# Two routers and an attention reordered: the first router in halves, full-height score matmuls, and an interleaved last stage

## The edit

Three parts. First router: the transposes, logits and choices of tiles 0 to 3 are placed among the last steps of the first attention (`routed_attention_steps`), `choose` and `place` work on four tiles each, and GpSimd's first four scatters wait for the first half's places alone. Second attention: keys of the first head of a pair are copied by GpSimd to a buffer of their own, whose other rows are zero, and then zeroed in the common buffer, so that both score matmuls of a unit cover rows 0 to 127; the division of a group is done one head at a time, at two steps, and the transposes oT stand later in the order. Last stage: X3, xT 3, lT 1, F1, rt1, F2, cum1 and tot1 are interleaved by `last_steps`, with banks given by a table; the weights F are split after the fifth tile instead of ahead of the first, and the bias of F2 is one matmul over 128 rows instead of two over one row.

```diff
+def routed_attention_steps():
+    between = {(5, 1): [("xT", 1, 0), ("xT", 1, 1)], (6, 0): [("xT", 1, 2), ("xT", 1, 3)],
+               (7, 0): [("lT", 0, 0)], (8, 0): [("rt0", 0)]}
+    steps = []
+    for t in range(T + 1):
+        if t < T:
+            steps += [("PT", t, 0), ("PT", t, 1)]
+        steps += between.get((t, 0), [])
+        if t > 0:
+            steps.append(("AV", t - 1))
+        steps += between.get((t, 1), [])
+    return steps + [("xT", 1, 4), ("xT", 1, 5), ("xT", 1, 6), ("cum0", 0), ("tot0", 0), ("xT", 1, 7),
+                    ("lT", 0, 1), ("rt0", 1), ("cum0", 1), ("tot0", 1)]
+F_ORDER = [(0, 0), (1, 0), (0, 1), (1, 1)]
+ROUTED = 2
...
+        if n >= lag and (n - lag) % T == 0 and n >= lag + 2 * T and (n - lag) // T - 2 != 2 * PAIRS - 3:
+            steps.append(("oT", (n - lag) // T - 2))
         if n >= lag:
             steps.append(("O", n - lag))
         if n == 1:
@@ -284,12 +290,31 @@
         group, place = divmod(n - lag, T)
         if group > 0 and place == 2:
             steps.append(("oU", group - 1))
-        if group > 0 and place == 4 and group - 1 != 2 * PAIRS - 3:
+        if group > 0 and place == 3:
+            steps.append(("oN", group - 1))
+        if group == 2 * PAIRS - 1 and place == 4:
             steps.append(("oT", group - 1))
         if n == UNITS + lag - 2:
             steps.append(("oT", 2 * PAIRS - 3))
-    return steps + [("X3", 0), ("oU", 2 * PAIRS - 1), ("X3", 1), ("X3", 2), ("oT", 2 * PAIRS - 1)] + [
-        ("X3", t) for t in range(3, T)]
+    return steps + [("X3", 0), ("oU", 2 * PAIRS - 1), ("oN", 2 * PAIRS - 1), ("X3", 1), ("X3", 2), ("oT", 2 * PAIRS - 1)] + [
+        ("X3", t) for t in range(3, T - 1)] + last_steps()
+def last_steps():
+    steps = [("xT", 3, t) for t in range(TH)] + [("X3", T - 1)]
+    steps += [("xT", 3, t) for t in range(TH, T - 1)] + [("lT", 1, 0), ("xT", 3, T - 1), ("F1", 0, 0), ("lT", 1, 1), ("rt1",)]
+    steps += [("F1", 1, 0), ("F1", 0, 1), ("F1", 1, 1)] + [("F2", t) for t in range(4)] + [("cum1",), ("tot1",)]
+    return steps + [("F2", t) for t in range(4, T)]
...
-            pool.wait_ge(route_ready, 1)
             for t in range(T):
+                pool.wait_ge(route_ready, 1 + t // TH)
...
+            pool.wait_ge(w_split, windex["Lv"] + 1)
+            pool.wait_ge(sq_lo, 4 * PAIRS)
+            pool.memset(f32(lone_keys)[64:128], 0.0).then_inc(keys_zeroed, 1)
+            pool.wait_ge(keys_zeroed, 1)
+            for c in range(PAIRS):
+                finished(pool, "L", c, T - 1, 1)
+                if c >= 2:
+                    finished(pool, "E", 2 * T * (c - 1) - 1)
+                both = slot[3][0:64, c // 2, 2 * (c % 2):2 * (c % 2) + 2, :].rearrange("p a i -> p (a i)")
+                pool.tensor_copy(lone_keys[0:64, c % 2, :], both.bitcast(F32)).then_inc(keys_copied, 1)
+                pool.wait_ge(keys_copied, c + 1)
+                pool.memset(both.bitcast(F32), 0.0).then_inc(keys_alone, 1)
...
-                        r = krows(b, MROWS)
-                        ins = pe.matmul(bank[:, bank_of[step] + b, :], stack(3, c, r, jt * P, (jt + 1) * P),
-                                        stack(2, c, r, ih * HALF, (ih + 1) * HALF), start=True, stop=True)
+                    pe.wait_ge(keys_alone, c + 1)
+                    w, every = slice(jt * P, (jt + 1) * P), slice(0, P)
+                    for b, keys in enumerate((lone_keys[:, c % 2, w], stack(3, c, every, jt * P, (jt + 1) * P))):
+                        ins = pe.matmul(bank[:, bank_of[step] + b, :], keys,
+                                        stack(2, c, every, ih * HALF, (ih + 1) * HALF), start=True, stop=True)
...
-                for v in range(2):
-                    pe.matmul(o, one_fr, b2_fr[v], start=v == 0, stop=False)
...
+                    pe.matmul(o, one_fr, b2_fr, start=True, stop=False)
...
+            def choose(th):
+                w = slice(th * TH, (th + 1) * TH)
+                name = ("rt0", th)
+                finished(dve, *name)
+                dve.tensor_tensor(L[:, w], by_tile(name), sbrow[:, :].unsqueeze(1).to_broadcast([P, TH, EXPERTS]),
+                                  ALU.add).then_inc(evicted[bank_of[name]], 1)
+                emptied(dve, *name)
+                link(dve.tensor_reduce(c_a[:, w], L[:, w], AX, ALU.max))
+                ins = dve.tensor_tensor(X[:, w], L[:, w], over_e(c_a[:, w], EXPERTS), ALU.subtract)
+                if th:
+                    ins.then_inc(logit_ready, 1)
+                link(dve.tensor_tensor(OH[:, w], L[:, w], over_e(c_a[:, w], EXPERTS), ALU.is_equal))
+                link(dve.tensor_tensor(Y[:, w], OH[:, w], over_t(K_REV16, EXPERTS, TH), ALU.mult))
+                link(dve.tensor_reduce(c_b[:, w], Y[:, w], AX, ALU.max))
+                dve.tensor_tensor(OH[:, w], Y[:, w], over_e(c_b[:, w], EXPERTS), ALU.is_equal).then_inc(onehot_ready, 1)
...
+            def place(th):
+                w = slice(th * TH, (th + 1) * TH)
+                tot, cum = ("tot0", th), ("cum0", th)
+                finished(dve, *cum)
+                finished(dve, *tot)
+                dve.wait_ge(onehot_ready, th + 1)
+                if th == 0:
+                    link(dve.memset(Z[:, 0, :], 0.0))
+                last = TH if th == 0 else T - 1
+                for t in range(th * TH + 1, last + 1):
+                    ins = dve.tensor_tensor(Z[:, t, :], by_tile(tot)[:, t - 1 - th * TH, :], Z[:, t - 1, :], ALU.add)
+                    if t < last:
+                        link(ins)
+                ins.then_inc(evicted[bank_of[tot]], 1)
+                emptied(dve, *tot)
+                dve.tensor_tensor(Z[:, w], by_tile(cum), Z[:, w], ALU.add).then_inc(evicted[bank_of[cum]], 1)
+                emptied(dve, *cum)
+                link(dve.tensor_tensor(Z[:, w], Z[:, w], OH[:, w], ALU.mult))
+                link(dve.tensor_reduce(c_d[:, w], Z[:, w], AX, ALU.add))
+                link(dve.tensor_scalar(c_e[:, w], c_b[:, w], -float(CAPR), float(SLOTS), ALU.mult, ALU.add))
+                link(dve.tensor_scalar(c_f[:, w], c_d[:, w], float(CAP), None, ALU.is_lt))
+                link(dve.tensor_scalar(c_g[:, w], c_d[:, w], float(CAP - 1), None, ALU.min))
+                link(dve.tensor_tensor(c_g[:, w], c_g[:, w], c_e[:, w], ALU.add))
+                link(dve.tensor_scalar(c_h[:, w], c_f[:, w], -1.0, 1.0, ALU.mult, ALU.add))
+                link(dve.tensor_tensor(c_d[:, w], c_g[:, w], c_f[:, w], ALU.mult))
+                link(dve.tensor_tensor(c_e[:, w], kst[:, K_TOK + th * TH:K_TOK + (th + 1) * TH], c_h[:, w], ALU.mult))
+                dve.tensor_tensor(idx[:, 0, w], c_d[:, w], c_e[:, w], ALU.add).then_inc(route_ready, 1)
...
+            def normalise_head(g, b):
                 finished(dve, "oU", g)
                 c, ih = g // 2, g % 2
-                for b in range(2):
-                    o = bank[:, b, 0:TH * (HD + 1)].rearrange("p (t m) -> p t m", t=TH)
-                    r = c_a[:, b * TH:(b + 1) * TH]
-                    link(dve.reciprocal(r.unsqueeze(2), o[:, :, HD:HD + 1]))
-                    h = 2 * c + b
-                    ins = dve.tensor_tensor(xn[:, ih * TH:(ih + 1) * TH, h * HD:(h + 1) * HD], o[:, :, 0:HD],
-                                            r.unsqueeze(2).to_broadcast([P, TH, HD]), ALU.mult)
-                    if b == 0:
-                        link(ins)
-                ins.then_inc(evicted[0], 1)
-                emptied(dve, "oU", g)
-                dve.sem_inc(o_ready, 1)
+                o = bank[:, b, 0:TH * (HD + 1)].rearrange("p (t m) -> p t m", t=TH)
+                r = c_a[:, b * TH:(b + 1) * TH]
+                link(dve.reciprocal(r.unsqueeze(2), o[:, :, HD:HD + 1]))
+                h = 2 * c + b
+                ins = dve.tensor_tensor(xn[:, ih * TH:(ih + 1) * TH, h * HD:(h + 1) * HD], o[:, :, 0:HD],
+                                        r.unsqueeze(2).to_broadcast([P, TH, HD]), ALU.mult)
+                if b == 0:
+                    link(ins)
+                else:
+                    ins.then_inc(evicted[0], 1)
+                    emptied(dve, "oU", g)
+                    dve.sem_inc(o_ready, 1)
...
+                if t == 4:
+                    normalise(3, 0, lambda t: xres[:, t, :])
+                    split_weight("F")
...
+                link(dve.memset(f32(b2_fr), 0.0))
+                link(dve.tensor_copy(b2_fr[0:1, :], rowb[0:1, :]))
+                link(dve.tensor_copy(b2_fr[32:33, :], rowb[32:33, :]))
+                dve.tensor_tensor(b2_fr[32:33, :], rowb[32:33, :], f32(b2_fr[32:33, :]), ALU.subtract).then_inc(b2_split, 1)
...
+    par[:, KROWS:, 1, :] = -100.0
```

More of the change, by code:

```diff
@@ L144, in plan_jobs @@
         add("XB", t, bank=t % 6)
[L145 to L158, removed]
+    for step in routed_attention_steps():
+        if step[0] == "PT":
+            add(*step, bank=2 * (step[1] % 2) + step[2])
+        elif step[0] == "AV":
+            add(*step, bank=4 + step[1] % 2)
```

(153 more changed lines are left out.)

188 lines of the change are left out of this document (82 added, 106 removed), and 3 rows, old and new, of the table LAST_BANKS.

## The computation

```python
def _L0_ffn_ref(x, switch_w, switch_b, expert_w, expert_b):     # E = 16, capacity = int(1.2 * N / E)
    logits = xf @ switch_w.T + switch_b
    probs = jax.nn.softmax(logits, axis=-1)
    route_probs = jnp.max(probs, axis=-1)
    routes = jnp.argmax(probs, axis=-1)
    oh = jax.nn.one_hot(routes, E, dtype=jnp.int32)
    pos = jnp.take_along_axis(jnp.cumsum(oh, axis=0), routes[:, None], axis=1)[:, 0] - 1
    keep = pos < capacity
    buf = jnp.zeros((E, capacity, D), dtype=xf.dtype).at[routes, pos].set(xf)
    y = jnp.einsum('ecd,efd->ecf', buf, expert_w) + expert_b[:, None, :]
    gathered = y[routes, jnp.minimum(pos, capacity - 1)]
    out = jnp.where(keep[:, None], gathered, xf) * route_probs[:, None]
...
def _L1_mix_ref(...):                                            # 8 heads, 16 splats per head
    qw, kw = splat_weights(q), splat_weights(k)
    logits = jnp.einsum('bihs,bjhs->bijh', qw, kw) / temp
    attn = jax.nn.softmax(logits, axis=2)
    out = jnp.einsum('bijh,bjhd->bihd', attn, v).reshape(b, t, d)
    return out @ out_w.T
...
def _L1_ffn_ref(hidden_states, router_w, w1, b1, w2, b2):         # E = 64, K = 2, CAP = 512, FFN = 256
    logits = jnp.einsum('th,eh->te', x, router_w)
    probs_full = jax.nn.softmax(logits, axis=-1)
    probs, idx = jax.lax.top_k(probs_full, K)
    ...
    h = jax.nn.gelu(jnp.einsum('nh,fh->nf', buf, w1) + b1, approximate=False)
    y = jnp.einsum('nf,hf->nh', h, w2) + b2
    gate = jnp.where(keep, flat_p[order], 0.0)
```

## Where the time went without the edit

| what | value |
|---|---|
| time, median of 3 runs | 908.46 us (906.35 to 911.83) |
| profiled execution | 909.68 us, span 907.9 us |
| TensorE busy | 803.0 us, 88% of the span |
| VectorE busy | 630.3 us, 69% |
| ScalarE busy | 372.4 us, 41% |
| GpSimd busy | 102.4 us, 11% |
| mean granted TensorE clock | 0.951 |

### Its profile

One profiled execution on the slowest core, in us unless ns is written; L12 is line 12 of the kernel. 1 busy time (PEld: TensorE's weight loads), 2 busy tenths in 40 slices (PEclk: granted clock), 3 DMA queues, 4 the chain that ended last, 5 costly groups with the idle time before them and its releaser, 6 DMA issues. The chain is left out here.

```text
span 907.9 us, 11554 instructions
## 1 busy us (share of the span) xinstructions
PE 803.0 (88%) x4058; PEld 575.9 (63%) x4058; DVE 630.3 (69%) x1207; ACT 372.4 (41%) x557; POOL 102.4 (11%) x76
## 2 busy tenths in 40 slices
PE   5999999999999960895899998998797999999788
PEld 3777888888778840563587777555463445446564
DVE  7667776776749557598853232778867888884976
ACT  2342343332313240475112117756315887884150
POOL 3000000000000005012280004443100000000010
PEclk9989999999999995898599999999898999999999
DMA  5571312210302414996311102000001000000002
GB/s 173 150 250 49 107 56 71 71 36 8 117 1 92 147 65 138 286 373 233 97 66 47 47 22 72 1 1 1 2 2 48 1 1 1 1 0 1 6 1 93
DMA packets 48152, 66.63 MB, mean 73 GB/s; under 512 B 4268, under 2 KB 22460, under 8 KB 48095
## 3 DMA queue, kind: packets, MB, share of 16 engines
q1 hardware_dynamic: 43903, 56.22, 19.4%
q0 software_dynamic: 2384, 6.92, 2.3%
q10 hardware_dynamic: 1808, 2.75, 0.8%
HBM read 56.38 MB, written 9.50 MB: 73 GB/s over the span
## 5 line engine op out<-in xcount | busy, mean ns | idle before, releaser
L879 PE MATMUL bank<-xT,slot 128*128 128x512 f32 (+1 forms) x248 | 105.9, 427 | 5.7 <-DVE xT L1626 5.7
L880 PE MATMUL bank<-xT,slot 128*128 128x512 f32 (+1 forms) x248 | 98.5, 397 | 0.0
L881 PE MATMUL bank<-xT,slot 128*128 128x512 f32 (+1 forms) x248 | 98.2, 396 | 0.0
L1350 ACT ACTIVATE slot<-bank 128x512 fp32r<-128x512 f32 (+3 forms) x60 | 34.2, 586 | 144.3 <-PE bank L1129 56.3
L879 PE MATMUL bank<-slot 128*128 128x512 f32 (+1 forms) x212 | 85.2, 402 | 4.1 <-issue 1.8
L2131 DVE TENSOR_REDUCE key<-bank 128x2 f32<-128x1024 f32 x64 | 75.2, 1218 | 14.5 <-PE bank L1189 14.5
L879 PE MATMUL bank<-slot,xT 128*128 128x512 f32 (+1 forms) x192 | 79.2, 412 | 3.7 <-DVE arena L2194 2.8
L881 PE MATMUL bank<-slot 128*128 128x512 f32 (+1 forms) x212 | 81.9, 386 | 0.0
L880 PE MATMUL bank<-slot 128*128 128x512 f32 (+1 forms) x212 | 81.8, 386 | 0.0
L881 PE MATMUL bank<-slot,xT 128*128 128x512 f32 (+1 forms) x192 | 77.0, 401 | 0.0
L1563 ACT ACTIVATE arena<-bank 128x1024 f32<-128x1024 f32 x64 | 65.7, 1027 | 27.7 <-PE bank L1255 27.6
(11 more groups left out here) (323 smaller groups left out, 1647.5 us busy)
## 6 DMA issues: line engine op xcount, KB each, us to landing
arena<-in_ewT SPq DMA_DIRECT2D x16, 1024.0 KB, 11.5
arena<-in_edge_attr SPq DMA_DIRECT2D x16, 512.0 KB, 4.0
wraw<-in_qkvT SPq DMA_DIRECT2D x3, 1024.0 KB, 5.2
expert_rows<-rows SPq DMA_DIRECT2D x1, 2560.0 KB, 14.0
wraw<-in_L_ffn_expert_b POOLq DMA_DIRECT2D x16, 160.0 KB, 5.8
expert_results<-wraw ACTq DMA_DIRECT2D x16, 160.0 KB, 5.7
xn<-in_x SPq DMA_DIRECT2D x4, 512.0 KB, 6.3
wraw<-in_L_mix_w_qkv SPq DMA_DIRECT2D x2, 1024.0 KB, 7.8
```

Source lines behind the costliest of these rows:

```text
L879: pe.matmul(out, L[1], R[0], start=start, stop=False, **kw)
L880: pe.matmul(out, L[0], R[0], start=False, stop=False, **kw)
L881: return pe.matmul(out, L[0], R[1], start=False, stop=stop, **kw)
L1350: act.activation(h, src, kw.pop("func", ACT.Copy), **kw).then_inc(hi_done, 1)
```

## Expected

TensorE was taken to bound the second attention and most of the last stage, the VectorE and GpSimd chain the first router. Gains of 7 + 7 + 10 = 24 us took 908.5 to 884.5 us, range 877 to 894 us.

## Timing with the edit

The kernel now needs 1.6% less time.

The changed kernel takes 893.5 us (890.69 to 893.81, 4 runs) beside 907.4 us (905.73 to 911.83, 4 runs) for the kernel before: a ratio of 0.9839, 95% interval 0.9818 to 0.9859, so about 14 us or 1.6% less. The profiled execution took 893.64 us, its span is 891.8 us, and its mean granted TensorE clock 0.949.

The account below looks back on a forecast made before the run.

Parts of the forecast that it names:

- First router: 7 us forecast: First router: about 6 us from sending four scatters earlier plus about 1 us from half-size choosing and moved transposes.
- four scatters fewer behind the last place: First router: eight scatters took 12.4 us after all places were known; leaving four there saves about 6 us.
- the 1 us for smaller choices and moved transposes: First router: half-size choosing and transposes moved into the attention give about 1 us more.
- Second attention: 7 us forecast: Second attention: full-height scores remove 0.13 us a unit, 8 us over 64 units, of which 7 counted.
- the strongest way to the other side: Second attention: full-height scores run one after the other, a unit grows about 0.43 us, time 918 us; slower had chance 0.03.
- the multiplication by 64 (less a little): Second attention: 0.13 us saved in each of 64 units, 8 us, counted as 7 since some units wait for other engines.
- Last stage: 10 us forecast: Last stage: filled TensorE idle time, later splitting of F and fewer bias matmuls, against exposed VectorE work: 10 us net.
- The bias was counted as eight matmuls at the usual pace: Last stage: eight bias matmuls at 0.23 us go, 1.8 us.
- The interleaved order was counted by TensorE's idle time: Last stage: interleaving fills most of TensorE's idle time, 8.7 us of the first 30 and 2.0 of the next 35.
- this exposure: Last stage: second router's places, hidden behind F2, and the evictions come to the end on VectorE; inside the 10 us net.

## Looking back

### Why the prediction was right, and where its terms were off

The forecast was 884.5 us in a range of 877 to 894 us, faster by over 0.5% with 0.94. The direction was right, and the measured 893.5 us lies just inside the upper edge, but the gain is 14 us and not 24; that it lies inside at all is in part luck, since one term of the last stage was far too small and another far too large. By the two traces the gain is 4.3 us in the first router, 5.1 us in the second attention and 6.1 us in the last stage. Main causes of the gain: matmuls over few rows were made full-height (3.8 us for the scores, measured by putting the 50-row ones back, and 5.3 us for the bias of the last product, read from its tiles, as no run put it back alone), and four scatters no longer stand behind the last place (5 us, measured by putting them back). Main cause of the shortfall: each sum was worked out on one engine, and the largest miss, in the last stage, is that VectorE became the end. With the place chain of the second router left out (the operations on VectorE that count each token's place in its expert, and the two TensorE products that feed them), the stage from the last score to the end is 7.3 us shorter in the changed kernel (74.1 instead of 81.4 us) and only 2.2 us in the kernel before (85.3 instead of 87.5 us), and 1.9 of these 2.2 us are the two products.

**First router: 7 us forecast, 4.3 measured.** That four scatters fewer behind the last place would be nearly the whole gain was right: with all eight put back behind the second half the kernel took 897.1 us, 5 us more by the ratios, and the stage 6.0 us more. Both terms were too large. The step that failed is the 1 us for smaller choices and moved transposes, which turned into a loss of 1.6 us: the last tile's chain is not shortened by the work that was moved ahead of it. The smaller choices did save 2.4 us behind the logits, but the transposes of the last four tiles' logits start 4.0 us later. TensorE now idles 2.8 us for that tile's normalisation and 1.6 us for its low part, and the logits after these waits run 0.42 us apart and not 0.23, at a granted clock of 0.50. And the four scatters left took 6.8 us, not half of 12.4: scatters take 1.5 to 2.0 us while VectorE runs its large splits of expert weights and just behind them, and 1.0 us else, and three of the four fall into that time. That VectorE's work slows them is only read from the coincidence, in both kernels; no run took it away.

**Second attention: 7 us forecast, 5.1 measured.** The mechanism was right: a pair of 50-row matmuls between 128-row ones cost 0.12 us more than two full ones, and the strongest way to the other side, that full height would make a unit 0.43 us longer, did not occur; the pair takes 0.46 us. With the 50-row scores alone put back, a unit without transposes is at 1.95 us again, and the first to the last score takes 131.5 instead of 127.7 us: full height gives 3.8 us. The failed step is the multiplication by 64 (less a little). In a middle group of 8 units five gain 0.12 to 0.13 us, the four without transposes or waits and the one with the transposes of the group's sums; the unit with the transposes back (oT) stays at 2.4 us (2.41 against 2.38), one stays near 1.95 us, and one now waits about 0.2 us for ScalarE's or VectorE's part, for which the old pace had left room. A group gains 0.5 us from full height, 8 x 0.13 = 1.0 us was counted. The other 1.3 us came with the split division and the moved transposes, which the forecast had not counted at all; which of the two gives them is not shown.

The Trainium skill, page "TensorEngine Tiling (Array Packing)", section "Key Properties", says that changing the tiling mode drains TensorE. This case's traces agree in kind: the gap in front of a 50-row pair is 0.33 us from the start of the matmul before, beside 0.23 us between full ones, and it is gone once all are full; that this gap is such a drain is not shown.

**Last stage: 10 us forecast, 6.1 measured.** Two sizes were wrong in opposite ways.

- The bias was counted as eight matmuls at the usual pace, 1.8 us. In the trace a tile of the expert layer's second product (F2) took 2.26 us before and 1.59 us with one full-height bias matmul, so the one-row pairs cost TensorE 8 x 0.67 = 5.3 us more. With the old order and the new bias, the stretch from the transposes of the router's logits (rt1) to the end was shorter than before by these 5.3 us (31.7 instead of 37.0 us). The prediction took the pace of full matmuls for one-row ones, though the same list in the attention had shown that short ones cost more.
- The interleaved order was counted by TensorE's idle time, 8.7 + 2.0 us. With the old order put back and the new bias kept, TensorE waited 11.2 us in the stage (7.0, 2.8 and 1.4 us) instead of 2.9 us, and the stage took 84.0 instead of 81.4 us: 8 us of waits were worth 2.6 us. In front of rt1 TensorE waits 6.9 us less than in that kernel (2.9 instead of 9.8 us) but also makes a quarter of the expert layer's first product there (12 matmuls, 2.7 us), and rt1 comes 3.8 us earlier; beside the kernel before it comes 1.9 us earlier. Behind rt1 it loses 1.1 us, and the reason is on VectorE: from its copy of the router's logits to its last eviction it takes 28.9 us after the change, with one wait of 2.1 us for a product that now stands behind four tiles of F2, and 27.9 us in the kernel with the old order and the new bias. In the latter the last eviction still waits 0.3 us for TensorE, so the two engines end together there; after the change VectorE alone is the end, and the order can only bring the beginning of its row forward.
- The prediction named this exposure ("come to lie at the end on VectorE") but had it within 10 us net without a sum of its own. From the rows before, the chain from rt1 to the last eviction could have been added up: about 15 us to the gates, 6.5 us for the places, 5.4 us for eight evictions.
- The idle time of TensorE behind the first output tile was not removed but moved. Before, it waited 2.8 us there for VectorE, which was splitting F first. After, VectorE splits F at 836.89 us, and this stands in front of the last evictions and of the normalisation that the fifth transpose waits for. TensorE's and VectorE's timelines after:

```profile
836.89 2.29 DVE L1696 TENSOR_TENSOR slot<-wraw,slot 128x2048 fp32r<-128x2048 f32 x1
...
846.03 2.82 PE L929 MATMUL bank<-kst,xn 128*128 128x128 f32 x12 [2.95 <-DVE xn L1723]
```

```profile
849.08 0.63 PE L922 MATMUL bank<-xT,slot 128*64 128x512 f32 x1
849.50 0.63 PE L923 MATMUL bank<-xT,slot 128*64 128x512 f32 x1
```

A wait of 2.95 us, and then router logits 0.42 us apart, at a granted clock of 0.50, until 851.6 us. In the kernel with the 50-row scores put back, whose last stage is the same, the granted clock was back at 1.00 after 2.7 us and not after 5.6 us, counted from the end of that wait, and the stage took 79.9 and not 81.4 us. What a split of F at another place would give was not tried.

What stays open: the 1.1 us that the stretch between the first router's sorted rows and the second attention was longer in this trace. In the experiments its length lay between 319.9 and 322.6 us, and no part of the change could be tied to it.

### What to carry to other kernels

Idle time of the busiest engine is an upper bound for what a new order can give. Before counting it, add up the longest chain of the other engines from the event that the order brings forward to the last store; here it was 28 us on VectorE, and it made 8 us of TensorE's waits worth 2.6 us.

A matmul over few rows between full ones cost more here than a full one in its place. Read its price as the period of the whole group less the full ones, and try zero rows around it: 0.9 us became 0.2 us for two one-row matmuls folded into one, 0.59 us became 0.46 us for a pair of 50-row ones.

When an order is undone for a test, undo the order of the helper engines too: with ScalarE's and VectorE's steps left at their new places the last stage took 91.0 us, with them put back 84.0 us.

### What the runs showed of the hardware that was not expected

Two one-row matmuls of 512 columns in front of six full ones cost 0.9 us together at a granted clock of 1.00, each about twice a full matmul's pace of 0.23 us. And an indirect scatter of 128 rows occupied GpSimd for 1.0 us or for up to 2.0 us, the long ones while VectorE ran 1.2 us operations on 128x1024 elements or at their end. That the one makes the other longer is not shown.

The same kind of coincidence lies in the chain that ends the changed kernel. VectorE's and GpSimd's timelines after:

```profile
863.02 0.69 DVE L2338 TENSOR_TENSOR arena<-arena,kst 128x512 f32<-128x512 f32 x1
...
867.67 1.67 DVE L2338 TENSOR_TENSOR arena<-arena,kst 128x512 f32<-128x512 f32 x1
```

```profile
867.36 1.42 POOL L905 TENSOR_TENSOR slot<-xn,slot 128x512 fp32r<-128x512 f32 x1 [0.28 <-ACT slot L1677]
```

The same operation took 0.69 us with GpSimd idle and 1.67 us while GpSimd split a part of the first product. Three operations of the chain are longer in this way, by 2.4 us together. No run moved GpSimd's work, so neither the cause nor the gain is shown.
